# The causal mask of the diagonal block: an add by VectorE in PSUM in place of a bf16 product on TensorE

## The diff under test

The product of mask and identity is no longer issued between the score products. VectorE, after the scores are ready, adds the bf16 mask to the diagonal block in place in PSUM, signals a semaphore of its own, waits on it, and then takes the row maximum as before.

```diff
-        s_ready, max_done, exp_done, rcp_done, pn_done = [
-            sem(name) for name in "s_ready max_done exp_done rcp_done pn_done".split()]
+        s_ready, causal_done, max_done, exp_done, rcp_done, pn_done = [
+            sem(name) for name in "s_ready causal_done max_done exp_done rcp_done pn_done".split()]
...
             def row_max(u, s):
                 dve.wait_ge(s_ready, 2 * NT * u + s + 1)
                 i = TILE[s]
+                n_keys = (i + 1) * P
+                own = sc[s % 2][:, 0, i * P:n_keys] if n_keys <= CH else sc[s % 2][:, 1, n_keys // 2 - P:n_keys // 2]
+                nc.vector.tensor_tensor(own, own, mask_b[:], ALU.add).then_inc(causal_done, 1)
+                dve.wait_ge(causal_done, 2 * NT * u + s + 1)
                 nc.vector.tensor_reduce(nmax[:, s % 4:s % 4 + 1], score_view(sc[s % 2], i), AX.X if i < 4 else AX.XY,
                                         ALU.max, negate=True).then_inc(max_done, 1)
...
                 for b, k0, wd in w:
                     mm(sc[s % 2][:, b, 0:wd], ql[0], kT[a][0][:, k0:k0 + wd], start=True, stop=False)
                     mm(sc[s % 2][:, b, 0:wd], ql[0], kT[a][1][:, k0:k0 + wd], start=False, stop=False)
-                b, k0, wd = w[-1]
-                mm(sc[s % 2][:, b, i * P - k0:i * P - k0 + P], ident_b[:], mask_b[:], start=False, stop=False)
                 for b, k0, wd in w:
                     last = mm(sc[s % 2][:, b, 0:wd], ql[1], kT[a][0][:, k0:k0 + wd], start=False, stop=True)
```

## The computation

```python
k = jnp.einsum('ihd,bpd->biph', W_K, x)
q = jnp.einsum('ihd,bpd->biph', W_Q, x)
v = jnp.einsum('ihd,bpd->biph', W_V, x)
scores = jnp.einsum('biph,biqh->biqp', k, q)
mask = jnp.tril(jnp.ones((pos, pos), dtype=x.dtype))
masked = scores * mask - jnp.float32(10000000000.0) * (1.0 - mask)
attn = jax.nn.softmax(masked / jnp.sqrt(jnp.float32(d_head)), axis=-1)
z = jnp.einsum('biqp,biph->biqh', attn, v)
...
x = x + attention(xn) + ternary_ffn(xn)      # layer 0
x = x + linear_attention(xn) + moe_ffn(xn)   # layer 1
```

## Baseline

| | |
|---|---|
| time, median of 3 runs | 788.37 us (786.39 to 789.92) |
| span of the profiled execution | 784.6 us |
| time of the profiled execution | not recorded apart from the three runs; its span is 3.8 us under their median |
| busy: TensorE / VectorE / ScalarE / GpSimd | 733.0 / 527.2 / 411.9 / 191.6 us |
| chain that ended last | TensorE 86%, VectorE 8%, ScalarE 3%, issue 2% |
| mean granted TensorE clock | 0.976 |

### One profiled run, no edit

The page is one execution under the profiler, slowest core; times in us unless marked ns, Lnnn a source line. Parts: engine busy times, 40 slices in busy tenths (PEclk is TensorE's granted clock), DMA queues, the critical chain, the costliest instruction groups (busy, mean ns, idle before and its releaser), DMA issues.

```text
span 784.6 us, 14598 instructions
## 1 busy us (share of the span) xinstructions
PE 733.0 (93%) x4518; PEld 612.6 (78%) x4518; DVE 527.2 (67%) x1138; ACT 411.9 (52%) x864; POOL 191.6 (24%) x293
## 2 busy tenths in 40 slices
PE   4699999999999999999999999999867899999996
PEld 3488788888888888888888888888755577777775
DVE  5876677768667766876767777676686644444545
ACT  3555636646654664665556376455644634433342
POOL 2324103302411320241132033013304222222201
PEclk9689999999999999999999999999997999999999
DMA  7300100100010010001001000001100000000001
GB/s 267 148 1 15 59 0 13 56 0 0 20 50 0 13 57 0 0 20 50 0 13 57 0 13 24 6 1 21 35 0 1 17 15 15 15 15 15 15 0 54
DMA packets 22038, 21.65 MB, mean 28 GB/s; under 512 B 4323, under 2 KB 21379, under 8 KB 21763
## 3 DMA queue, kind: packets, MB, share of 16 engines
q1 hardware_dynamic: 22018, 21.41, 8.6%
HBM read 17.74 MB, written 3.67 MB: 27 GB/s over the span
## 4 chain that ended last, share of the span: by engine, by line
PE 86%; DVE 8%; ACT 3%; issue 2%; POOL 0%; DMA 0%; DVEq 0%; POOLq 0%; ACTq 0%
PE gp L1300 11%; PE gp L1301 10%; PE gp L1302 10%; PE tp L1306 8%; PE sc L1355 5%; PE sc L1350 4%; PE sc L1351 4%; PE tp L1650 4%; PE tp L1300 3%; PE tp L1301 3%; PE tp L1302 3%; PE gp L1636 3%; PE gp L1306 3%; PE tp L1424 2%; PE sc L1353 1%
## 5 line engine op out<-in xcount | busy, mean ns | idle before, releaser
L576 POOL TENSOR_SCALAR prob<-prob,rinv 128x1024 f32<-128x1024 f32 (+7 forms) x128 | 95.5, 747 | 210.1 <-DVE rinv L995 210.1
L705 ACT ACTIVATE prob<-sc,nmax 128x1024 f32<-128x1024 f32 (+7 forms) x128 | 95.2, 744 | 86.6 <-DVE nmax L990 86.6
L990 DVE TENSOR_REDUCE nmax<-sc 128x1 f32<-128x1024 f32 (+7 forms) x128 | 96.5, 754 | 54.4 <-PE sc L1355 53.3
L1306 PE MATMUL tp<-ident,prob 128*128 128x128 f32 x576 | 83.3, 274 | 4.8 <-DVE pT1l L1003 4.8
L1306 PEld LDWEIGHTS tp<-ident,prob 128*128 128x128 f32 x576 | 67.8, 140 | 13.4 <-DVE pT1l L1003 5.4
L714 ACT ACTIVATE pT1h<-tp 128x512 fp32r<-128x512 f32 (+3 forms) x128 | 59.3, 517 | 27.3 <-PE tp L1306 27.3
L1003 DVE TENSOR_TENSOR pT1l<-tp,pT1h 128x512 fp32r<-128x512 f32 (+3 forms) x128 | 69.1, 581 | 3.6 <-ACT pT1h L714 3.2
L1300 PE MATMUL gp<-pT1h,vh 128*128 128x512 f32 (+2 forms) x128 | 50.0, 391 | 0.6
L714 ACT ACTIVATE pT0h<-tp 128x512 fp32r<-128x512 f32 (+1 forms) x64 | 27.2, 438 | 42.4 <-PE tp L1306 42.1
L1302 PE MATMUL gp<-pT1h,vl 128*128 128x512 f32 (+2 forms) x128 | 46.0, 359 | 0.0
L1301 PE MATMUL gp<-pT1l,vh 128*128 128x512 f32 (+2 forms) x128 | 46.0, 359 | 0.0
(11 more groups left out here) (420 smaller groups left out, 2169.5 us busy)
## 6 DMA issues: line engine op xcount, KB each, us to landing
raw_q<-in_L_attn_W_Q_dram SPq DMA_DIRECT2D x8, 256.0 KB, 2.8
raw_k<-in_L_attn_W_K_dram SPq DMA_DIRECT2D x8, 256.0 KB, 2.7
raw_v<-in_L_attn_W_V_dram SPq DMA_DIRECT2D x8, 256.0 KB, 3.0
raw_q<-in_L_attn_W_O_dram SPq DMA_DIRECT2D x8, 256.0 KB, 2.6
raw_gu<-_L_ffn_gate_up_proj_dram SPq DMA_DIRECT2D x8, 192.0 KB, 2.7
acc<-in_L_attn_x_dram SPq DMA_DIRECT2D x2, 512.0 KB, 4.1
raw_fc<-in_L_ffn_w_fc_dram SPq DMA_DIRECT2D x1, 1024.0 KB, 9.1
raw_pr<-in_L_ffn_w_proj_dram SPq DMA_DIRECT2D x1, 1024.0 KB, 11.3
```

What stands on the lines that cost most here:

```text
L576: nc.gpsimd.tensor_scalar(prob[s % 4][:, 0:w], prob[s % 4][:, 0:w], rinv[:, s % 4:s % 4 + 1], 1.0, ALU.mult, ALU.mult).then_inc(pn_done, 1)
L705: nc.scalar.activation(prob_view(prob[s % 4], TILE[s]), score_view(sc[s % 2], TILE[s]), ACT.Exp, bias=nmax[:, s % 4:s % 4 + 1], accum_out= ...
L990: nc.vector.tensor_reduce(nmax[:, s % 4:s % 4 + 1], score_view(sc[s % 2], i), AX.X if i < 4 else AX.XY, ALU.max, negate=True).then_inc(max ...
L1306: last = nc.tensor.transpose(g[:, k * P:(k + 1) * P], b, idn)
```

## Measured

Run time stayed within half a per cent, up by 0.43%.

With the mask added by VectorE the kernel takes 790.91 us (median of 5 runs, 789.86 to 792.58) against 787.25 us before on the same chip; the ratio is 1.0043, 95% interval 1.0027 to 1.006. The change costs some 3.4 us where about 9 us less were forecast.

What follows compares the result with a forecast made beforehand. TensorE was taken to bound the attention rounds. From 788.4 us, 15.5 us saved on TensorE and 6 us given back through late VectorE work made 779 us, with 771 to 789 us in 8 cases of 10.

Steps and rivals of the forecast that it cites:

- TensorE is the bound, and a mask product costs 0.13 us for a tile: Attention rounds: TensorE busy 527.69 of 540 us; dropping its mask product starts each tile's transposes 0.13 us sooner.
- the 15.5 us of the sum: Saving on TensorE over 128 tiles, estimated at 15 to 16 us, nearly all on the path.
- An add takes 0.32 us: VectorE's added 128x128 operation out of PSUM per tile, with the row maximum waiting for it: 0.32 us, 5 us a round.
- One or two late hand-overs a round, some 6 us given back; elsewhere the idle time swallows the add: In steps 3 to 6 adds make VectorE free the second transpose bank 0.4 to 0.9 us late, once or twice a round.
- The hand-over that was named: VectorE's pair of subtractions freeing the transpose banks ends at 324.72; the second bank is wanted at about 324.8 us.
- 152 us idle in attention: VectorE's idle time in the attention rounds, 28% of the stretch, taken as room for the adds, but not everywhere.
- The way to the other side: VectorE paces all 16 steps, 812 us: The whole add reaches TensorE: 128 x (0.32 - 0.13) = 24 us added; not expected; chance of any slower result 0.09.

## Afterwards

### Why the prediction was wrong

**The main cause.** Attention runs in eight rounds of 16 steps, one step for each tile of 128 query rows of a head. VectorE subtracts the low part of a result out of its PSUM bank (the rest that ScalarE's rounded copy, the high part, leaves), and TensorE may then write to that bank: a hand-over. Of 16 adds in a round, those that stand ahead of a hand-over without slack make TensorE wait. With the add as in the change and TensorE's product kept as well, a round took 69.55 us instead of 67.85, and all of the 1.70 us came in five of its 16 steps, 0.23 to 0.46 us each. With the add only in the nine steps that feed these hand-overs the kernel took 795.2 us, ratio 1.0126; with it only in the other seven 783.79 us, ratio 0.9975, faster than before. In four of the five steps it is VectorE's time: the cost stayed when, with the mask itself left out, an add of the same size, which neither wrote to PSUM nor held up the row maximum, was put behind the maximum. The fifth, step 8, lost its cost there (from 0.34 to 0.01 us), and the trace shows why: it is the later maximum that comes back through ScalarE's list.

**TensorE is the bound, and a mask product costs 0.13 us for a tile.** Right in the mechanism, too large in the sum. Read from the starts, the saving is 0.09 to 0.14 us in the steps that show it. (128 times 0.13 us would be 16.6 us; the 15.5 us of the sum are 0.12 us a tile.) But with the mask left out altogether the kernel gained 11.6 us (ratio 0.9853) and not 15.5: in four of the 16 steps nothing is saved. There TensorE, coming earlier, finds a bank not yet free: at step 15 its wait for the subtractions of the transposes grew from 0.39 to 0.51 us, at step 4 seven transposes took 1.09 us where they had taken 0.93, at step 8 the product with V starts 0.15 us behind the end of the low part either way, and at step 14 the transposes start 0.71 us behind the first score product either way. Busy for 98% of the stretch did not mean that nothing else was close behind.

**An add takes 0.32 us.** Right: 0.294 us in the mean, and 0.03 us until the row maximum starts; from start to start 0.32 us in step 4.

**One or two late hand-overs a round, some 6 us given back; elsewhere the idle time swallows the add.** This is the step that failed. The saving alone was 11.6 us and the change ended 3.4 us slower, so 15.0 us were given back. The hand-over that was named, the transpose banks of step 4, was rightly found, and its step is 0.35 us longer than without any mask, just below the 0.4 to 0.9 us expected. But only the banks of the transposes were looked at, and of those only this one; at step 15 the wait for a transposes' bank grew from 0.39 to 0.70 us. The two banks of the projections and the products with V change hands in the same way, and VectorE's low parts free those too: step 2 lost 0.32 us, step 8 0.33, step 13 0.32 and step 15 0.52 against the kernel without a mask, and all five 1.84 of 2.08 us a round. That VectorE had 152 us idle in attention said nothing on this: after the change it still had 15 us idle in each round, and TensorE waited for it all the same.

**The way to the other side: VectorE paces all 16 steps, 812 us.** It didn't. Eleven steps took the add without any loss. The time got over to the other side by a milder way that the prediction didn't name, hand-overs in five steps of a round instead of one or two.

**The path through ScalarE** was missing from the prediction. In step 8 VectorE was idle before the add and again before the late low part; the later row maximum moved the exponential, and with it a high part that stands behind the exponential in ScalarE's list. The Trainium skill, in the table at the head of "TensorE: Matmul & The Clock Gate", gives ScalarE's and VectorE's queues as strictly first in, first out; the trace agrees, for the products of the high part's bank had ended at 334.46, ScalarE then stood idle for 1.28 us before the exponential, and the high part started only at 336.31, as the exponential ahead of it ended.

### What to carry to other kernels

Work moved to an engine with idle time costs what it delays, not what its share of busy time says: list every bank or buffer that this engine frees, and for each compare the end of the freeing operation with the start of the one that wants it. A hand-over without slack often shows no idle time before the change, since overlapping products hide it; starts, and not idle times, tell. Where only some instances of a moved operation stand ahead of such a hand-over, move the others alone: here seven of the 16 adds made the kernel faster, and all 16 made it slower.

### What the runs showed of the hardware

An add on VectorE with both inputs and its output in SBUF usually took 0.28 us, but in 15 of 128 cases 0.40 to 0.74 us, and each of these ended 0.14 us after the end of a GpSimd instruction that it overlapped, the division of the probabilities in SBUF (one in step 4: GpSimd from 328.79 to 329.70, the add from 329.09 to 329.83). The add of the change, with one input in PSUM, overlapped such a division by over 0.25 us in 40 cases and never took more than 0.30 us. The Trainium skill, "SBUF — State Buffer", section "SBUF: two separate sides", says that a VectorE operation with two SBUF inputs and a GpSimd operation that reads SBUF exclude each other, and that whichever starts second is blocked; the trace agrees, with those 15 cases.

A mask product of 128 columns cost 0.12 us among the score products although only 0.04 us (median) lie between its start and that of the next product: the rest shows in the product behind it, whose line has a mean of 0.40 us with the mask and 0.34 to 0.35 us without. Its own row, 0.23 us, is about as far off on the other side.
